# Text values in five tiles a group, rows gathered tile by tile, and the joint loop entered over the text's memory

## The diff under test

Values are computed per tile of 128 rows of a group, five a group, in the slots that `VALUE_AT` lists, into a ring of three tiles `v_out`; DMAs copy each item's one or two pieces from there into the old ring `v_tok`. On VectorE the attention output comes ahead of the keys, half of the last keys go to ScalarE, and the score scale moves from the keys into the causal mask. At the start, position and token rows are gathered and added tile by tile, and the loads of layer 1 wait for them. At the joint entry, the product tables are made inside the slots, and item 0's position scores go into memory that lies over `v_tok`, `pT` and `aT`, among the last three image tiles; the position tile has two buffers, the loop starts at step -1, and the wait for all stores comes at step 0 (on the DMA queue at step 1).

```diff
+VALUE_AT = {0: (0, 2), 2: (0, 3), 3: (0, 4), 6: (1, 0), 7: (1, 1)}
-            (1, 1): (12, 13), (1, 2): (14, 15), (1, 3): (16, 17), (1, 4): (18, 19, 20)}
+            (1, 1): (12, 13), (1, 2): (14, 15), (1, 3): (16, 17)}
-TURN_FIRST_AT = {(1, 2): (0,), (1, 3): (1,), (1, 4): (2,)}
-PREP_TURNS = {1: 3, 3: 4}
+TURN_FIRST_AT = {(1, 2): (0,), (1, 3): (1,)}
+PREP_AT = {(1, 0): (0, 1), (1, 1): (2, 3), (1, 2): (4, 5)}
+EMBED_LAST = 18
...
-        pos_out = sb("pos_out", [128, NH, WIN])
-        pos_left = sb("pos_left", [128, 2, 3, WIN])
+        pos_odd = sb("pos_odd", [128, NH, WIN])
+        pos_out = [pv_all[:, 0:NH * WIN].rearrange("p (h w) -> p h w", h=NH), pos_odd[:, :, :]]
+        pos_left = at_all[:, 0:2 * 3 * WIN].rearrange("p (r h w) -> p r h w", r=2, h=3)
...
-        steps = range(-3, B)
+        steps = range(-1, B)
...
             load_layer(0)
+            for j in range(NTL):
+                sp.wait_ge(emb_in[j].sem, 32)
             load_layer(1)
...
+            def move_value(n):
+                s, i = n // G, n % G
+                need(sp, pv_ps, 0, n - RING + 1)
+                for j, p0, k, r0 in value_pieces(i):
+                    need(sp, v_sb, s, j + 1)
+                    sp.dma_start(v_tok[r0:r0 + k, n % RING, :, :].rearrange("p h e -> p (h e)"),
+                                 v_out[p0:p0 + k, (NTL * s + j) % 3, :, :].rearrange("p h e -> p (h e)")).then_inc(v_in[n % RING].sem, 16)
+
+            for t in range(-1, STEPS):
+                for i in range(G):
+                    if 0 <= G * t + i + 1 < G * STEPS:
+                        move_value(G * t + i + 1)
+                    for l in range(2, LAYERS):
+                        if (t, i) == (GROUPS * (l - 1) + 1, 5):
+                            need(sp, h_ok, GROUPS * (l - 1) - 1, NTL)
+                            load_layer(l)
...
             for u in steps:
+                if u == 1:
+                    text_over(sp)
...
             for j in range(NTL):
+                pool.indirect_dma_start(pos_row[:, j, :], None, pos_emb,
+                                        bass.IndirectOffsetOnAxis(pid_sb[:, j:j + 1].bitcast(U32), 0)).then_inc(emb_in[j].sem, 16)
                 gather(0, j)
...
             def weighted(n):
 
-                pe.wait_ge(v_sb.sem, min(n + 3, G * STEPS))
+                value_moved(pe, n)
+                pe.wait_ge(v_sb.sem, valued_by[(n + 3) // G, (n + 3) % G])
...
-            def value(s, i):
-                l = s // GROUPS
-                cols = slice(i * TXT, (i + 1) * TXT)
-                need(pe, aT_sb, s, i - 2)
-                mm(bank[4][0:TXT, 0:D], hT[:, s % 2, 0, cols], wa[:, l % 2, A_V:A_V + D], start=True, stop=False)
-                mm(bank[4][0:TXT, 0:D], hT[:, s % 2, 1, cols], wa[:, l % 2, A_V + D:A_V + 2 * D],
-                   start=False, stop=True).then_inc(v_ps.sem, 1)
+            def value(s, j, n):
+                m, l = tile_rows(j), s // GROUPS
+                cols, out = slice(128 * j, 128 * j + m), bank[4][0:m, 0:D]
+                pe.wait_ge(wa_in[l % 2].sem, 16 * (l // 2 + 1))
+                pe.wait_ge(tr_sb.sem, 2 * transposed["h", s, j] + 2)
+                need(pe, aT_sb, 0, min(n - 2, G * STEPS))
+                need(pe, v_sb, s, j)
+                mm(out, hT[:, s % 2, 0, cols], wa[:, l % 2, A_V:A_V + D], start=True, stop=False)
+                mm(out, hT[:, s % 2, 1, cols], wa[:, l % 2, A_V + D:A_V + 2 * D], start=False, stop=True).then_inc(v_ps.sem, 1)
...
+            position_pair(0, 0)
+            embed_tile(EMBED_LAST)
+            position_pair(0, 1)
+            embed_tile(EMBED_LAST + 1)
+            need(pe, pos_dve, 0, 1)
+            need(pe, pos_act, 0, 1)
+            position_pair(0, 2)
...
+            def embed_first(j):
+                dve.wait_ge(emb_in[j].sem, 32)
+                tile = h_all[:, j, :]
+                V.tensor_tensor(tile, tile, pos_row[:, j, :], ALU.add).then_inc(emb_done.sem, 1)
...
+            def value(s, j):
+                m, l, k = tile_rows(j), s // GROUPS, NTL * s + j
+                need(dve, v_ps, s, j + 1)
+                if k >= 3:
+                    for n in items_of(k - 3):
+                        value_moved(dve, n)
...
+                    if 0 <= n - 3 < G * STEPS:
+                        attend(n - 3)
                     if i == 1 and is_group(t):
                         keys(t, 1)
                     if i == 5 and is_group(t + 1):
                         keys(t + 1, 0)
-                    if 0 <= n - 3 < G * STEPS:
-                        attend(n - 3)
...
             def copy_positions(n, unit):
                 need(dve, pos_ps, n, unit + 2)
-                positions_written(dve, n - 1)
+                positions_written(dve, n - 2)
...
             for u in steps:
                 project, down = jobs(WO_AT, u), jobs(DOWN_J_AT, u)
+                if u == 0:
+                    text_over(dve)
+                    dve.wait_ge(pads.sem, PADS)
```

More of the change, by code:

```diff
@@ L265, in early_fusion, with embedded @@
                         transposed[which, t + lag, j] = len(transposed)
+        valued_by, count = {}, 0
+        for t in range(-1, STEPS + 2):
+            for i in range(G):
+                valued_by[t, i] = count
+                count += i in VALUE_AT and is_group(t + VALUE_AT[i][0])
+        def embedded(s, j):
+            return j + 1 if s == 0 else NTL + s
         def turn_bank(which, j):
@@ L289, in early_fusion, with value_pieces, items_of, value_moved @@
         text_pieces = [sum(len(pieces(g * GT + 128 * j, tile_rows(j), TXT, IMG)) for j in range(NTL)) for g in range(GROUPS)]
+        def value_pieces(i):
+            out, at_ = [], i * TXT
+            while at_ < (i + 1) * TXT:
+                k = min(128 - at_ % 128, (i + 1) * TXT - at_)
+                out.append((at_ // 128, at_ % 128, k, at_ - i * TXT))
+                at_ += k
+            return out
+        v_pieces = [[0] for r in range(RING)]
+        for n in range(G * STEPS):
+            v_pieces[n % RING].append(v_pieces[n % RING][-1] + len(value_pieces(n % G)))
+        def items_of(k):
+            first, j = G * (k // NTL), k % NTL
+            return range(first + 128 * j // TXT, first + (128 * j + tile_rows(j) - 1) // TXT + 1)
+        def value_moved(engine, n):
+            engine.wait_ge(v_in[n % RING].sem, 16 * v_pieces[n % RING][n // RING + 1])
         def text_over(engine):
@@ L487, in load_tile @@
                     sp.dma_start(hc[0:rows_of(k), k % RH, :], h_in[first:first + rows_of(k), :]).then_inc(ring.sem, 16)
[L489 to L512, removed]
             def write_positions(n):
@@ L542, in write_left @@
                                      ).then_inc(left_written[q % 2].sem, 16)
+            def move_value(n):
[6 more added lines that the diff above has]
+            for t in range(-1, STEPS):
+                for i in range(G):
+                    if 0 <= G * t + i + 1 < G * STEPS:
[4 more added lines that the diff above has]
+                            load_layer(l)
+                    if i == 5 and t >= STEPS - 2:
+                        for j in range(NTL):
+                            store_text(t - STEPS + 2, j)
+            for j in range(NTL):
+                store_text(GROUPS - 2, j)
+            need(sp, v_ps, STEPS - 1, NTL)
+            sp.dma_start(prep[:, 0:P_W], w_prep).then_inc(prep_in.sem, 16)
+            for t in range(2):
+                for i in range(G):
+                    for e in EMBED_AT.get((t, i), ()):
+                        load_patches(e + PAT)
+                        if e >= 3:
+                            store_image(e - 3)
+                    if (t, i) in TILES_IN_AT:
+                        need(sp, s_ps, STEPS - 1, G)
+                        sp.wait_ge(h_stored[0].sem, 16 * text_pieces[0])
+                        for r in range(3):
+                            sp.wait_ge(e_out[r].sem, 16 * e_pieces[r][1])
+                    for k in TILES_IN_AT.get((t, i), ()):
+                        load_tile(k)
+                    if i in DOWN_AT and STEPS + t + DOWN_AT[i][0] == STEPS - 1:
+                        store_text(GROUPS - 1, DOWN_AT[i][1])
+            for e in range(EMBED_LAST - 3, EMBED_LAST):
+                store_image(e)
+            write_positions(0)
+            for e in range(EMBED_LAST, ETL):
+                store_image(e)
+            write_left(0)
             def read_positions(n):
@@ L559, in store_result @@
                 sp.dma_start(out_rows[first:first + rows_of(k), :], yj[0:rows_of(k), k % 3, :]).then_inc(y_out[k % 3].sem, 16)
+            need(sp, h_ok, STEPS - 1, NTL)
+            need(sp, gelu_ok, STEPS - 1, 12)
+            read_positions(0)
+            for r in range(3):
+                sp.wait_ge(e_out[r].sem, 16 * e_pieces[r][2])
+            for k in front_jobs(0):
+                load_tile(k)
             for u in steps:
+                if u == 1:
+                    text_over(sp)
```

(130 more changed lines are left out.)

259 lines of the change are left out of this document (107 added, 152 removed).

## The computation

```python
# image part: 82 tokens an item
tok = concat([cls, einsum('bnd,ed->bne', patches, W) + b])
img = layernorm(tok) * gamma + beta
# text part: 5 layers, D=192, 12 heads of 16
h = tok_emb[ids] + pos_emb[position_ids]
for i in range(5):
    q, k, v = split(h @ c_attn_w[i] + c_attn_b[i])
    w = (q @ k.T) * 16 ** -0.5
    w = w * causal + -10000.0 * (1 - causal) + ext_mask
    a = softmax(w) @ v
    n = layernorm(h + a @ c_proj_w[i] + c_proj_b[i]) * ln1_w + ln1_b
    h = layernorm(n + gelu(n @ c_fc_w[i] + b1) @ mlp_proj_w[i] + b2) * ln2_w + ln2_b
# joint part: image and text tokens, S=159, 12 heads of 64 (keys), 16 (values)
x = concat([img, h])
# grouped q, k, v; scores = content + rel_shift(position scores); softmax; output projection
# residual, layernorm, then gelu feed-forward with residual
```

## The kernel as it stood

| | |
|---|---|
| median of 3 runs | 1956.13 us (1954.59 to 1957.84) |
| the profiled execution's own time | 1956.59 us |
| its span | 1954.8 us |
| busy: TensorE / VectorE / ScalarE / GpSimd | 1850.8 / 1501.3 / 1336.1 / 1302.3 us |
| first query products of the text | 30.39 us |
| last weighted sums of the text | 1225.6 us |
| first score addition of the joint loop | 1316.73 us |

### One profiled run, no edit

How to read it: one execution, slowest core, us unless ns; L and a number is a source line. 1 busy time by engine, 2 the same in 40 slices (tenths; PEclk the granted TensorE clock), 3 DMA queues, 4 the chain that set the end, 5 groups by cost and what they waited for, 6 DMA issues and landing times. The chain is left out here.

```text
span 1954.8 us, 65819 instructions
## 1 busy us (share of the span) xinstructions
PE 1850.8 (95%) x24910; PEld 1386.4 (71%) x24910; DVE 1501.3 (77%) x3818; ACT 1336.1 (68%) x3002; POOL 1302.3 (67%) x1746
## 2 busy tenths in 40 slices
PE   5899999999999999999999999878899999999988
PEld 3677777777777777777777777754566666666666
DVE  3789988888988898988899888566756666666552
ACT  1377777777777778777777777227677677767762
POOL 4788778778787777877787777543645554554343
PEclk8799999999999999999999999989999999999999
DMA  7000000100001000010000000347655656465520
GB/s 240 10 12 2 2 3 2 55 2 3 2 3 56 2 2 2 2 56 2 2 3 2 9 12 10 101 139 201 181 152 141 165 154 167 128 178 146 146 59 19
DMA packets 99892, 125.63 MB, mean 64 GB/s; under 512 B 7373, under 2 KB 87515, under 8 KB 95185
## 3 DMA queue, kind: packets, MB, share of 16 engines
q1 hardware_dynamic: 98382, 118.96, 22.1%
q0 software_dynamic: 1200, 2.46, 0.4%
HBM read 66.88 MB, written 54.51 MB: 62 GB/s over the span
## 5 line engine op out<-in xcount | busy, mean ns | idle before, releaser
L614 POOL TENSOR_TENSOR sc_all<-sc_all,ext_all 77x924 f32<-77x924 f32 x160 | 316.9, 1981 | 39.2 <-DVE sc_all L1706 37.6
L854 ACT ACTIVATE pT<-bank 77x462 f32<-77x462 f32 x320 | 159.0, 546 | 167.5 <-PE bank L1065 166.8
L911 ACT ACTIVATE ej<-ej,mn 128x159 f32<-128x159 f32 x480 | 198.3, 419 | 47.8 <-DVE mn L1884 47.6
L1706 DVE TENSOR_TENSOR sc_all<-bank,cst 77x924 f32<-77x924 f32 x160 | 178.0, 1113 | 62.0 <-PE bank L1055 61.7
L1143 PE MATMUL bank<-wc,gel 128*128 128x192 f32 (+1 forms) x1200 | 216.8, 331 | 5.4 <-DVE qk_all L1763 3.3
L1143 PEld LDWEIGHTS bank<-wc,gel 128*128 128x128 f32 (+1 forms) x1200 | 196.8, 187 | 14.8 <-issue 10.4
L619 POOL TENSOR_TENSOR sc_all<-sc_all,mx 77x924 f32<-77x924 f32 x80 | 138.6, 1732 | 82.8 <-DVE mx L1711 82.7
L1711 DVE TENSOR_REDUCE mx<-sc_all 77x12 f32<-77x924 f32 x160 | 175.8, 1099 | 0.3 <-POOL sc_all L614 0.2
L1065 PE MATMUL bank<-cst,sc_all 77*77 77x77 f32 x1920 | 162.8, 235 | 9.0 <-DVE sc_all L1706 9.0
L1065 PEld LDWEIGHTS bank<-cst,sc_all 77*77 77x77 f32 x1920 | 158.2, 151 | 17.8 <-issue 11.0
L848 ACT ACTIVATE sc_all<-sc_all 77x924 f32<-77x924 f32 x160 | 156.0, 975 | 1.3
(11 more groups left out here) (187 smaller groups left out, 5065.0 us busy)
## 6 DMA issues: line engine op xcount, KB each, us to landing
pos_scratch<-pos_out SPq DMA_DIRECT2D x128, 285.0 KB, 4.4
pos_in<-pos_scratch SPq DMA_DIRECT2D x32, 954.0 KB, 5.4
pos_scratch<-pos_left SPq DMA_DIRECT2D x64, 142.5 KB, 3.2
pos_in<-pos_scratch SPq DMA_DIRECT2D x32, 238.5 KB, 6.3
row<-in_rows SPq DMA_DIRECT2D x5, 672.0 KB, 5.2
pat<-in_patches SPq DMA_DIRECT2D x21, 153.0 KB
qk_all<-h_in SPq DMA_DIRECT2D x32, 96.0 KB
out<-yj SPq DMA_DIRECT2D x32, 96.0 KB
```

Of the source, the lines that this page charges most:

```text
L614: nc.gpsimd.tensor_tensor(sc[:, k, :, :], sc[:, k, :, :], e.broadcast_to([TXT, NH, TXT]), ALU.add).then_inc(biased.sem, 1)
L854: nc.scalar.activation(pT[:, 6 * half:6 * half + 6, :].rearrange("p h k -> p (h k)"), bank[half][0:TXT, 0:6 * TXT], ACT.Identity).then_inc ...
L911: nc.scalar.activation(e, e, ACT.Exp, bias=mn[:, p, k:k + 1], scale=-1.0, accum_out=dn[:, p, k:k + 1]).then_inc(ex_ok.sem, 1)
L1706: V.tensor_tensor(dst, src, msk, ALU.mult).then_inc(masked.sem, 1)
```

## On the chip

Slower: a run takes 6.6% more time than it did.

The changed kernel takes 2085.5 us (median of 4, 2084.98 to 2087.96) against 1956.95 us before: the ratio is 1.0661, with a 95% interval of 1.0643 to 1.068. The profiled execution spans 2086.2 us, with a mean granted clock of 0.955 (0.981 before).

| stretch, us | before | after | difference |
|---|---|---|---|
| up to the first weighted sum | 56.4 | 57.8 | +1.4 |
| text loop, first to last weighted sum | 1169.2 | 1295.6 | +126.4 |
| from there to the first score addition of the joint loop | 91.1 | 94.2 | +3.1 |
| the rest | 638.1 | 638.6 | +0.5 |

What follows compares the result with a forecast made beforehand. The prediction took TensorE to bound the steady text loop, busy for 1075.16 of 1100 us. Its terms, 39 + 8 + 10 + 4 = 61 us off 1956, gave about 1895 us, with a range of 1860 to 1928 us.

Steps and rivals of the forecast that it cites:

- the move of half the last keys to ScalarE: Text loop: half of the last keys' copies leave VectorE for ScalarE, so VectorE sheds work; no size given.
- The value term of 39 us: Text loop: value products for 100 tiles in place of 160 items remove 60 x 0.66 = 39 us of TensorE work.
- almost one for one: Steady text loop: work taken off TensorE should shorten the loop by nearly as much.
- The wait for the attention output: Text loop: the first product's wait, 19.0 us in 60 places, goes in part, giving 8 us.
- The joint entry: Entry of the joint loop: starting the position scores' chain before the text is over should give 10 us.
- The start: Start of the kernel: earlier position and token rows give perhaps 4 us.
- The rival that the prediction feared: Text loop: value copies, queued with weight loads, arrive late, costing 128 us, so 2023 us; chance of slower 0.05.

## Review

### Why the prediction was wrong

**The cause of the loss.** The prediction was 1895 us, by 61 us of gains; the kernel took 2085.5 us, 129 us more than before. The text loop has 20 steps of eight slots each. The change gave the copies of the first half of the last keys (the keys of the last heads of a layer) out of PSUM bank 7 to ScalarE, at the end of slot 4, behind the copies of transposed weights and rows, a table load of 1.28 us and the exponents. TensorE's next product, the first tile of the feed-forward's down product, writes into bank 7. It waited 5.36 us in the step looked at, 85.9 us in 16 places between 100 and 1200 us, and the granted clock fell to 0.50, so that the 12 instructions of this product took 4.18 us in place of 2.11. With only these copies put back on VectorE the changed kernel took 1962.4 us, 123 us less. With only these copies moved to ScalarE (and the score scale moved into the causal mask for them), the kernel before took 2076.8 us, 121 us more. That the place in the queue is the main cause, and not the engine, is shown by a third run: with the copies still on ScalarE but right behind those of the last queries the kernel took 1983.8 us, the stall was 1.55 us, and the clock fell in only four of 18 steps.

The Trainium skill, page "PSUM — Partial Sum Buffer", section "Engine vs sequencer instructions", calls the queues of ScalarE, VectorE and GpSimd strictly first in, first out. The trace agrees: the keys' data were there when the queries were copied at 720.96, and their copy began at 726.03, after four other pieces of work.

**The step that failed.** The prediction named the move of half the last keys to ScalarE as work that VectorE sheds, a gain, and gave it no price, so that it stood in the sum at nothing. It didn't ask who waits for those copies. They release a bank, and what their move cost came from when they run: a wait of 5.36 us in a step, and the slow stretch behind it. Between the last queries' copy and the new place of the keys' copy stood 3.8 us of ScalarE work, to be read from the program's order and the durations of the profile before.

**The half-speed stretch** was not in the sum at all. It is worth about 1.8 to 2.8 us a step: the step of the changed kernel was 66.10 or 67.06 us, that with the keys on VectorE 59.75, and of the differences of 6.35 and 7.31 us the stall explains 5.36 - 0.82 = 4.54. The Trainium skill, page "TensorE: Matmul & The Clock Gate", section "HAM oscillation — how this bites in real kernels", tells of a kernel whose repeated wait lets the clock fall each time, so that the work behind each wait starts cold. The trace agrees: behind the stall of 5.2 to 5.4 us the clock is 0.50 in each of the 17 steps between 100 and 1200 us. With the copies early in ScalarE's queue, behind a stall of 1.55 us, it fell in four of 18 steps.

**The value term of 39 us** counted two products for each of 100 tiles in place of two for each of 160 items: 60 pairs fewer at 0.66 us each, read from the right rows, and a product of 128 rows does take 0.33 us (705.73 to 706.06) like one of 77. But no gain came. With the keys back on VectorE TensorE's busy time in a step fell by 1.6 us (1075.16 / 1100 x 59.38 = 58.04 to 1038.38 / 1100 x 59.75 = 56.40, where 39 us would be 1.95; a tile that follows a wait takes 0.73 us and not 0.66), while its idle time rose by 2.0 us, and the step went from 59.38 to 59.75 us. The idle time has names: in 1100 us the up product's wait for the transposed rows came to 32.7 us, where there was none, and the down product's wait for the last keys went from 3.3 to 15.0 us, together 2.4 us a step. The tiles stand in slots 0, 2, 3, 6 and 7, so the products went from slots 1, 4 and 5. There the next product waits for a copy by another engine, and the value product had only filled that wait: from the last transpose to the next product slot 4 takes 1.10 us with a value product and 1.10 us without, slot 5 1.42 and 1.26 us. The rule "almost one for one" came from a busy share of 98%, and that share counts work that hides a wait like any other. Cutting short the value products of slots 1, 4 and 5 in the kernel before took 1.3 us of work a step away and gave 0.2 us.

Putting the tiles into slots 1 to 5, with a ring of four, gave 12 us (1950.8 us), where some 42 were expected by this reasoning. So the filled waits are shown, but they are only a part: without them, and with the keys on VectorE, the whole change is 6 us faster than the kernel before, and not 61. Other waits grew in that run, by about 0.8 us a step; why, these runs don't settle. Cutting slots 0, 6 and 7 short took 0.8 us of TensorE's busy time a step away and gave 0.4 us.

**The wait for the attention output**, put at 8 us, did shrink, from 19.0 us to 7.5 us in the same 1100 us, and was lost among new waits.

**The joint entry**, an earlier start of the position scores' chain put at 10 us, gained nothing. The position matmuls begin 62.1 us behind the text's last weighted sum in place of 72.0 us, so the start is 10 us earlier, as forecast. But from there to the first score addition it takes 32.1 us in place of 19.1 us. The queue that issues the position stores also issues the stores of the last image tiles between them, and VectorE, in order, first waited 6.75 us for rows of the next tiles, until 1444.48; the additions followed at 1447.57. This was read from the trace and not tried by a run, so the cause is not shown.

**The start**, earlier position and token rows put at 4 us, gained nothing either: the first queries come 9 us earlier, and TensorE then waits 8.80 us, as the second group's rows could be added only at 35.62 us, when their gathers had landed, in place of 30.92. The first weighted sum came at 57.8 us, 56.4 before. This, too, was only read from the trace.

**The rival that the prediction feared**, late value copies, was no part of it: TensorE's waits in the loop name no DMA, and the kernel with the value copies but the keys on VectorE took 1962.4 us. That its price of 128 us is near the measured 129 us is chance; the loss came once a step and by another mechanism.

### What to carry to other kernels

When a copy out of PSUM moves to another engine, find the next writer of that bank and read how much work stands ahead of the copy in the new engine's queue; that delay, and the clock that fell with it, was the price here, and the engines' loads did not tell it. A product that TensorE executes between a transpose and the product that needs the transposed copy may be only the filling of a wait: take the start-to-start time of its neighbours, not its duration, as what its removal can give. A busy share of 98% did not tell here whether work taken away would shorten the loop.

### What was not expected of the hardware

A stall of 4.4 to 5.4 us was followed by 0.50 of the granted clock in every step between 100 and 1200 us of the two kernels that had it, for some 3 to 6 us of the work behind it. A stall of 1.55 us was followed by it in four of 18 steps. A float32 product of 32 rows and 8 columns took 0.16 us from its start to the next product's (736.57 to 736.73, with slots 0, 6 and 7 cut short), against 0.33 us for one of 77 rows and 192 columns: a 24th of the columns took half the time.
